# Weight and row transposes by DMA instead of TensorE in an attention and feed-forward kernel

## What was changed

The eight TensorE transposes of each quantised weight step and of each tile of normalised rows, and ScalarE's copy out of PSUM, become one DMA transpose on SyncE's queue, between the loads and the stores. w_gate_up steps and rows land straight in the operand buffers; w_proj steps land in a spare part of x2T, from where ScalarE copies (and widens) them, now after the Square of the odd chunks. SyncE issues them in a fixed order, w_gate_up step b - 4 behind the load of batch b. TensorE waits for all four row tiles of a block, and in block 0 for the pairs of weight steps. The PSUM that is freed gives the attention output two banks, and the identity matrices in 16 bit go.

```diff
-        acc = [psum(f"acc{i}", [P, D], F32) for i in range(2)]
-        w_bank = psum("w_bank", [P, 2 * D], BF16)
-        x_bank = psum("x_bank", [P, 2 * D], F16)
-        attn_out, vt_bank = acc
-        ss_bank = w_bank[:, 0:2 * TPB].bitcast(F32)
+        acc = [psum(f"acc{i}", [P, D], F32) for i in range(3)]
+        ss_bank = psum("ss_bank", [P, TPB], F32)[:, :]
+        attn_out, vt_bank = acc[0:2], acc[2]
...
+            def turn_w(n, p):
+                sp.wait_ge(w_quant, n + 1)
+                sp.dma_start_transpose(WT[:, 2 * n:2 * n + 2, :].rearrange("p a (k r) -> p (a k) r", r=P),
+                                       w_q[p][:, :]).then_inc(w_turned[p], 16)
+
+            def turn_wp(j, f):
+                sp.wait_ge(w_quant, GU_STEPS + 2 * j + f + 1)
+                wait(sp, wp_ready, 2 * j + f - 1)
+                sp.dma_start_transpose(wp_rows_turned[f].rearrange("p (c r) -> p c r", r=P),
+                                       w_q[f][:, :]).then_inc(w_turned[f], 16)
+
+            def turn_x2(t, at, parts):
+                sp.wait_ge(x2l_ready, t + 1)
+                wait(sp, x2_turned, t * 16)
+                sp.dma_start_transpose(row(x2T, at).rearrange("p (a r) -> p a r", r=P),
+                                       parts.rearrange("p a n -> p (a n)")).then_inc(x2_turned, 16)
+
+            def store(t):
                 sp.wait_ge(out_ready, t + 1)
                 sp.dma_start(batch(out, t), row(X1, t)).then_inc(out_done, 16)
+
+            for b in range(B):
+                load(b, b % 2)
+                if b >= TPB:
+                    turn_w(b - TPB, b % 2)
+            for t in range(TPB):
+                turn_w(B - TPB + t, t % 2)
+                turn_x2(t, t, x2_parts_early[t % 2][:, :, :])
+            for j in range(NJ):
+                for f in range(2):
+                    turn_wp(j, f)
+            sp.wait_ge(wp_ready, WP_STEPS)
+            turn_x2(TPB, TPB, x2_late[0][:, :, :])
+            turn_x2(TPB + 1, TPB + 1, x2_late[1])
+            for u in range(TPB):
+                store(u)
+                if u < TPB - 2:
+                    turn_x2(TPB + u + 2, TPB + u + 2, x2_late[0][:, :, :] if u % 2 == 0 else x2_late[1])
+            for b in range(1, BLOCKS):
+                if b < BLOCKS - 1:
+                    for u in range(TPB):
+                        turn_x2(b * TPB + TPB + u, (b - 1) * TPB + u, x2_parts[:, :, :])
+                for u in range(TPB):
+                    store(b * TPB + u)
             sp.wait_ge(out_done, 16 * TILES)
 
 
@@ -314,7 +350,7 @@
                     for t in range(TPB + 1, 2 * TPB):
...
-            def wt_out(n):
-
-                act.wait_ge(wt_done, n + 1)
-                dst = WT[:, bass.ds(n * 2, 2), :] if not isinstance(n, int) else WT[:, 2 * n:2 * n + 2, :]
-                nc.scalar.activation(dst.rearrange("p a n -> p (a n)"), w_bank[:, :], ACT.Copy).then_inc(wt_ready, 1)
-
             def x2_high(t, rows, parts, buffers=1):
                 act.wait_ge(x2_ready, t + 1)
-                wait(act, xt_done, t + 1 - buffers)
+                wait(act, x2_turned, t * 16 + 16 - 16 * buffers)
                 nc.scalar.activation(parts[:, 0, :], rows[:, :], ACT.Copy).then_inc(x2h_ready, 1)
-
-            def xt_out(t, at):
-                act.wait_ge(xt_done, t + 1)
-                nc.scalar.activation(row(x2T, at), x_bank[:, :], ACT.Copy).then_inc(xt_ready, 1)
...
@@ -423,47 +441,42 @@
                                              scale=1.0 / X_SCALE).then_inc(silu_ready, 1)
                         if first and cc in (0, 2):
                             spread_scales(j * 2 + (GU_STEPS + cc // 2))
-                            if cc == 2:
-                                wp_out(j, 0)
-                            elif isinstance(j, int) and j == 0:
-                                wt_out(GU_STEPS - 1)
-                            else:
-                                wp_out(j - 1, 1)
-                        if end and cc == 3:
-                            wp_out(j, 1)
...
                         nc.scalar.activation(silu[p][:, :], h[p][:, :], ACT.Square).then_inc(sq_ready, 1)
+                        if first and cc == 1 and not (isinstance(j, int) and j == 0):
+                            wp_out(j - 1, 1)
+                        if first and cc == 3:
+                            wp_out(j, 0)
...
-                        if cc == 3 and not first and not last:
-                            xt_out((b + 1) * TPB + j, at_next * TPB + j)
...
-                act.wait_ge(wt_done, j * 2 + (GU_STEPS + f + 1))
+                act.wait_ge(w_turned[f], j * 16 + 16 * (GU_STEPS // 2 + 1))
                 dst = WpT[:, CPS * f:CPS * (f + 1), bass.ds(j * P, P)]
-                nc.scalar.activation(dst, w_bank[:, :].rearrange("p (c d) -> p c d", d=P), ACT.Copy).then_inc(wt_ready, 1)
+                nc.scalar.activation(dst, wp_rows_turned[f].rearrange("p (c d) -> p c d", d=P),
+                                     ACT.Copy).then_inc(wp_ready, 1)
...
-            def residual(b):
+            def residual(b, p):
                 dve.wait_ge(av_done, b + 1)
-                nc.vector.tensor_tensor(row(X1, b), row(X1, b), attn_out[:, :], ALU.add).then_inc(res_ready, 1)
+                nc.vector.tensor_tensor(row(X1, b), row(X1, b), attn_out[p][:, :], ALU.add).then_inc(res_ready, 1)
...
-            def transpose_w(n, p):
-
-                pe.wait_ge(w_quant, n + 1)
-                wait(pe, wt_ready, n)
-                for k in range(CPS):
-                    last = nc.tensor.transpose(w_bank[:, k * P:(k + 1) * P], w_q[p][:, k * P:(k + 1) * P], identb[:, :])
-                last.then_inc(wt_done, 1)
-
             def attend(b, p):
                 pe.wait_ge(sig_ready, b * 2 + 2)
                 pe.wait_ge(vt_ready, b + 1)
-                wait(pe, res_ready, b)
+                wait(pe, res_ready, b - 1)
                 for n in range(KD):
-                    last = nc.tensor.matmul(attn_out[:, :], VT[p][:, n * P:(n + 1) * P], scores[p][:, n, :],
+                    last = nc.tensor.matmul(attn_out[p][:, :], VT[p][:, n * P:(n + 1) * P], scores[p][:, n, :],
                                             start=(n == 0), stop=(n == KD - 1))
                 last.then_inc(av_done, 1)
-
-            def transpose_x2(t, parts):
-                pe.wait_ge(x2l_ready, t + 1)
-                wait(pe, xt_ready, t)
-                for part in range(2):
-                    for k in range(KD):
-                        at = (part * KD + k) * P
-                        last = nc.tensor.transpose(x_bank[:, at:at + P], parts[:, part, k * P:(k + 1) * P],
-                                                   ident16[:, :])
-                last.then_inc(xt_done, 1)
...
             def slot(b, p, half):
                 transpose_ctx(b, p, 16 * (half + 1))
                 qk(b, p)
-                if ln2_slot(b - 2):
-                    transpose_x2(b - 2 - LN2_AT, x2_parts_early[(b - 2 - LN2_AT) % 2])
-                if not isinstance(b, int) or b >= 2:
-                    transpose_w(b - 2, p)
                 attend(b - 1, 1 - p)
...
-            transpose_x2(TPB - 1, x2_parts_early[(TPB - 1) % 2])
             attend(LAST, 1)
-            transpose_w(LAST - 1, 0)
...
                 with pe.Fori(0, NJ) as j:
-                    pe.wait_ge(xt_ready, b * TPB + TPB)
+                    pe.wait_ge(x2_turned, b * (16 * TPB) + 16 * TPB)
                     for cc in range(PER_J):
+                        if first and cc % 2 == 0:
+                            pe.wait_ge(w_turned[cc // 2], j * 16 + 16 * (GU_STEPS // 4 + 1))
...
-                        if first and cc in (0, 2):
-                            transpose_w(j * 2 + (GU_STEPS - 1 + cc // 2), 1 - cc // 2)
-                        if cc == PER_J - 1 and not first and not last_block:
-                            transpose_x2((b + 1) * TPB + j, x2_parts)
...
                 if first:
-                    pe.wait_ge(wt_ready, STEPS - 1)
+                    pe.wait_ge(wp_ready, WP_STEPS - 1)
                 for u in range(TPB):
                     wait(pe, out_ready, b * TPB + (u - 1))
                     for c in range(HC):
-                        if first and u == 0 and c == HC // 4:
-                            transpose_w(STEPS - 1, 1)
                         if first and u == 0 and c == HC // 2:
-                            pe.wait_ge(wt_ready, STEPS)
+                            pe.wait_ge(wp_ready, WP_STEPS)
...
-
-                        if first and u == 1 and c == HC // 2 - 3:
-                            transpose_x2(TPB, x2_parts)
-                        if first and u == TPB - 1 and c == HC // 2 - 1:
-                            transpose_x2(2 * TPB - 1, x2_parts)
```

More of the change, by code:

```diff
@@ L88, in xattn_ffn @@
         ident = sb("ident", [P, P], F32)
-        ident16 = sb("ident16", [P, P], F16)
-        identb = sb("identb", [P, P], BF16)
         ones = sb("ones", [P, 1], F32)
```

(69 more changed lines are left out.)

## The computation

```python
x = x + xattn(layernorm(x), ctx, ctx)   # 16 batches of 128 x 512, fp32
#   xattn: out = V @ sigmoid(Q^T K / sqrt(128)), K = V = ctx of the batch
x = x + ffn(layernorm(x), w_gate_up, w_proj)
#   ffn: wq = ternary(w)                # bf16, groups of 64: clip(round(w / mean|w|), -1, 1) * mean|w|
#        gate, up = split(x @ wq_gate_up^T)   # w_gate_up 4096 x 512
#        h = silu(gate) * up; hn = rms_norm(h)
#        out = hn @ wq_proj^T           # w_proj 512 x 2048
```

## Where the time went without the edit

| what | value |
|---|---|
| median of 3 runs | 516.03 us (514.22 to 516.08) |
| span of the profiled execution | 512.2 us |
| busy TensorE, VectorE, ScalarE, GpSimd | 479.9, 331.1, 233.8, 242.0 us |
| TensorE busy from 320 to 512 us | 188.75 us |
| VectorE busy from 320 to 512 us | 78.93 us |
| weight transposes on TensorE, 128x128 each | 192 |
| row transposes on TensorE, 128x128 each | 128 |

### Its profile

One profiled execution on the slowest core, in us unless ns is written; L12 is line 12 of the kernel. 1 busy time (PEld: TensorE's weight loads), 2 busy tenths in 40 slices (PEclk: granted clock), 3 DMA queues, 4 the chain that ended last, 5 costly groups with the idle time before them and its releaser, 6 DMA issues.

```text
span 512.2 us, 7864 instructions
## 1 busy us (share of the span) xinstructions
PE 479.9 (94%) x2282; PEld 284.4 (56%) x2282; DVE 331.1 (65%) x522; ACT 233.8 (46%) x332; POOL 242.0 (47%) x197
## 2 busy tenths in 40 slices
PE   6998898999898779899999999999999999999997
PEld 3564555555443334388544458854445884444685
DVE  5999999999889988942277871147776104555311
ACT  3978687789867467532244430024443002333100
POOL 5656565588336656742256652026556102544300
PEclk9999999999999999899999999999999999999999
DMA  7344444441212112001000000100000010000011
GB/s 186 98 96 94 102 82 104 84 96 27 41 23 41 20 20 41 0 14 45 25 0 0 0 0 22 41 20 0 0 0 0 20 41 22 0 0 0 0 42 41
DMA packets 12432, 19.08 MB, mean 37 GB/s; under 512 B 1152, under 2 KB 5248, under 8 KB 12416
## 3 DMA queue, kind: packets, MB, share of 16 engines
q0 software_dynamic: 5504, 6.29, 8.5%
q1 hardware_dynamic: 6912, 12.59, 7.7%
HBM read 20.97 MB, written 4.19 MB: 49 GB/s over the span
## 4 chain that ended last, share of the span: by engine, by line
PE 57%; DVE 20%; issue 14%; ACT 4%; DMA 2%; POOL 1%; DVEq 0%; ACTq 0%; SPq 0%; POOLq 0%
PE pair L843 32%; PE acc L864 23%; DVE w_q L527 4%; DVE w_q L522 4%; DVE w_q L531 3%; ACT half_b L351 2%; DVE w_q L539 2%; DMA X<-x 1%; DVE w_sum L502 1%; DVE X L496 1%; DVE w_q L535 1%; PE x_bank L789 1%; DVE h L678 1%; ACT scale_b L353 1%; DVE normed L491 1%
## 5 line engine op out<-in xcount | busy, mean ns | idle before, releaser
L843 PE MATMUL pair<-x2T,WT 128*128 128x512 f16 (+1 forms) x1024 | 227.0, 383 | 0.0
L843 PEld LDWEIGHTS pair<-x2T,WT 128*128 x1024 | 100.1, 99 | 119.7 <-issue 4.7
L295 POOL TENSOR_TENSOR sq_acc<-sq_acc,silu 128x512 f32<-128x512 f32 x64 | 99.7, 1558 | 127.8 <-ACT silu L437 127.8
L864 PE MATMUL acc<-WpT,h_hi 128*128 128x512 f32 x256 | 101.2, 395 | 0.0
L864 PE MATMUL acc<-WpT,h_lo 128*128 128x512 f32 x256 | 99.8, 390 | 0.0
L678 DVE TENSOR_TENSOR h<-silu,pair 128x512 f32<-128x512 f32 x64 | 43.9, 685 | 53.6 <-PE pair L843 48.0
L437 ACT ACTIVATE silu<-h 128x512 f32<-128x512 f32 x64 | 40.2, 628 | 83.7 <-DVE h L678 83.7
L422 ACT ACTIVATE silu<-pair 128x512 f32<-128x512 f32 x64 | 37.8, 591 | 76.4 <-PE pair L843 76.4
L779 PE MATMUL acc<-scores,VT 128*128 128x512 f32 x128 | 58.6, 601 | 8.8 <-DVE X L496 8.8
L721 DVE SCALAR_TENSOR_TENSOR X<-acc,inv_rms,X 128x512 f32<-128x512 f32 (+1 forms) x16 | 12.0, 750 | 71.8 <-PE acc L864 66.8
L864 PEld LDWEIGHTS acc<-WpT,h_hi 128*128 128x128 f32 x256 | 48.1, 188 | 10.0
(11 more groups left out here) (75 smaller groups left out, 549.8 us busy)
## 6 DMA issues: line engine op xcount, KB each, us to landing
X<-x SPq DMA_DIRECT2D x16, 256.0 KB, 2.9
C<-ctx SPq DMA_DIRECT2D x16, 256.0 KB, 2.6
w_in<-w_gate_up POOLq DMA_DIRECT2D x16, 256.0 KB, 3.9
out<-X SPq DMA_DIRECT2D x16, 256.0 KB, 2.0
w_in<-w_proj POOLq DMA_DIRECT2D x8, 256.0 KB, 4.0
```

Source lines behind the costliest of these rows:

```text
L295: nc.gpsimd.tensor_tensor(sq_acc[:, :], sq_acc[:, :], silu[cc % 2][:, :], ALU.add).then_inc(acc_ready, 1)
L843: last = nc.tensor.matmul(pair[p][:, side, :], w[:, k * P:(k + 1) * P], rows, start=(k == 0 and part == 0), stop=(k == KD - 1 and part == 1))
L864: last = nc.tensor.matmul(acc[u % 2][:, :], rows[:, c, u * P:(u + 1) * P], WpT[:, c, :], start=(c == 0 and part == 0), stop=(c == HC - 1 a ...
```

## Forecast, written ahead of the run

The prediction took VectorE to set the pace up to about 145 us and TensorE in the last three blocks. It summed 516 + 11 (seam) + 2 (ScalarE's copies) - 7 (transposes off TensorE) = 522 us, range 513 to 531.

## Timing with the edit

New time over old: 1.0535, so slower.

The change makes the kernel slower: 542.65 us (542.04 to 543.29, 4 runs) against 515.12 us for the kernel before on the same chip, a ratio of 1.0535 with a 95% interval of 1.0507 to 1.0564. The profiled execution spans 540.1 us, 27.9 us more than before.

What follows compares the result with a forecast made beforehand.

Steps and rivals of the forecast that it cites:

- The attention stage hardly changes, since VectorE sets its pace: Up to about 145 us: VectorE busy 59.44 of 60 us, so taking work off TensorE and ScalarE gives almost nothing.
- The seam costs 11 us: Between attention and first feed-forward block: TensorE's first chunk waits for four row tiles; h 6 to 10 us late, plus clock.
- A weight and a row transpose behind it: At the seam, in SyncE's queue behind step 15: the two transposes together estimated at 3 to 7 us.
- The slower clock: First chunk after the seam: TensorE idles from 139 us, so a lower granted clock may cost 2 to 3 us more.
- ScalarE's copies of the turned projection weights cost 2 us: On ScalarE: the copies stand ahead of its next activation and the last of them lands later, 2 us.
- Taking transposes off TensorE in the last stretch gives 7 us: Last three blocks, TensorE the limit: twelve row batches and the last weight batch leave, at 0.61 us per batch; about 7 us.
- The other side, a single attention bank that paced the slots, 0.6 us each: Attention stage: 0.6 us in each of 16 slots comes free, transposes land within 3 us; 509 us, chance of faster 0.13.

## Afterwards

### Why the prediction was right or wrong

The prediction had the sign right and the size wrong: 6 us of loss were forecast (522 us against 516 us), with a range that ended at 531 us, and the kernel takes 542.65 us instead of 515.12 us. The step that failed is the one that put the cost of the DMA transposes in the attention stage at almost nothing: VectorE comes out of that stage 13.2 us late.

The main cause is that the DMA transposes make the first feed-forward product late: 171.70 us instead of 144.61 us in the profiles. Two things make these 27.1 us. VectorE reaches the end of the attention stage 13.2 us late, because transposes get in the way of other DMA work and of ScalarE there; and it then idles 13.8 us, because the fourth tile of rows stands in SyncE's queue behind the weight step that VectorE finishes last. With the row transposes put two weight steps earlier in the queue the kernel took 1.0263 times the time before instead of 1.0535; with the first twelve weight transposes as plain copies of the same bytes (weights left unturned), 1.0403; with these two and ScalarE's copy of the last but one projection step moved ahead of its wait, 1.0049.

- **The attention stage hardly changes, since VectorE sets its pace.** This step failed. That VectorE set the pace was right, and it is why taking work off TensorE brought nothing. But the prediction took the transposes for free on the DMA side. The same semaphore releases a step's transpose and the load of the weights two steps ahead, and beside the transpose that load lands after 5.7 us instead of 3.8 us. VectorE had no slack for it and began to wait: steps 3 to 11 take 72.0 us instead of 66.3 us, and 66.6 us, without any wait for that load, with plain copies in place of the transposes. The Trainium skill, on its page "Advanced Engine Details and Errata", section "X-Bar Transpose (TRN2)", has transposing DMAs as fast as regular ones; here a transpose of 256 KB landed after 4.4 us and a plain copy in its place after 2.3 us, and the measurement decides. In the last four slots another 6.3 us are lost: VectorE waits 6.7 us for loads of weights there instead of 1.7 us, and ScalarE 10.6 us for two row transposes. With the row transposes one weight step earlier in the queue ScalarE does not wait for them and these slots lose 4.6 us, with two steps earlier 1.9 us.
- **The seam costs 11 us.** The mechanism was right, the term too small: 13.8 us of idle VectorE. A weight and a row transpose behind it were put at 3 to 7 us, from a plain load of 2.6 us; from the issue of the one at 156.90 us to the first matmul at 165.16 us it was 8.3 us. The slower clock, put at 2 to 3 us, was there: the granted clock was 0.58 after 10.37 us without matmuls, and h came 6.5 us after the chunk's start, where the chunk had taken 3.6 us.
- **ScalarE's copies of the turned projection weights cost 2 us.** The mechanism was there, the term too small: 1.2 us in the chunks of block 0 and 5.3 us at its end, where TensorE waits 8.33 us for a copy that stands behind the last Square. With that copy ahead of ScalarE's wait this end costs 1.4 us.
- **Taking transposes off TensorE in the last stretch gives 7 us.** The mechanism was right, the term too large: 5.4 us. The 0.61 us of eight transposes counts the tail that overlaps the next matmul; the chain of the kernel before has 0.46 us for them. And of the thirteen batches that were counted into the last three blocks only eight stand there: four batches of rows and the last weight batch stand in the projections of block 0. Eleven batches lie in the stretch that gives back 5.4 us, and eleven times 0.46 us is 5.1 us.
- **The other side, a single attention bank that paced the slots, 0.6 us each.** It did not come: with two banks, no transposes on TensorE and plain copies instead, the slots from step 3 to 11 take as long as before (66.6 against 66.3 us).

What stays open is how far the number of packets, 43,392 under 512 bytes instead of 1,152, and how far something else in transposing delays the load; no run changed the packets alone, and a plain copy also occupies SyncE for 0.47 us instead of 1.23 us.

### What to carry to other kernels

Work moved from a busy engine to DMA is not free even where the engine has slack: look for the loads that start at the same semaphore, and for the engine that has no slack when they land later. In a queue that works in order, put a transfer behind the one whose data is ready before its own, not behind the one that is ready last; here that place alone was worth 2.7%. And before work is taken off an engine, see whether it sets the pace in that stage: 27 of the 40 batches of eight transposes (24 of weights, 16 of rows) stood in stages in which TensorE did not (busy 54.55 us of 60 in the attention stage, beside 59.44 us of VectorE, and 55.74 us of 68 in the chunks of block 0).

### What the runs showed of the hardware

- A DMA transpose of 256 KB within the core's memory landed after 4.4 us between other transfers, 6.0 to 6.2 us where a weight and a row transpose follow each other, and 3.0 us alone in the later blocks; SyncE is mostly occupied 1.23 us to issue one, and 0.47 us for a plain copy in its place.
- VectorE's bf16 multiplication of two 128x1024 tiles takes 0.674 us or 1.275 us, as GpSimd is idle or at work at that moment, and both count as busy. In the run in which GpSimd's subtraction came behind this multiplication, with a fill by ScalarE and 4 KB copies in place of the first twelve weight transposes, steps 3 to 11 took 62.5 us instead of 66.3 us. The Trainium skill, on its page "SBUF — State Buffer", section "SBUF: two separate sides", tells of a port pair that the two engines hold in turn for a whole instruction; the two durations agree with it.
